# Filling TensorE's waits between cross-attention and experts with products of constants

## The chip, the core and the metric

The kernel runs on one core of a Trainium2 chip. A core has TensorE (matrix products; it also transposes, by a product with the identity), VectorE, ScalarE, GpSimd (POOL in the tables) and SyncE, which issues the DMAs. Each runs its own list of instructions in order, and they wait for each other on semaphores. The time is the device time of one execution, in microseconds (us); lower is better. In the tables of the profile PE is TensorE's products, PEld its weight loads, DVE is VectorE, ACT is ScalarE, PEclk the granted share of TensorE's clock: 1.00 is 2.4 GHz, 0.50 is 1.2 GHz.

## What is computed

Two decoder layers over x of shape (2, 512, 128) with a context of (2, 77, 128). Each layer is self-attention, cross-attention to the context, and a layer of experts, each on layer-normed input and added to x. The change lies in the first layer, between its second and third line:

```python
x = x + _L0_attn_ref(_layernorm(x), ...)              # causal, one softmax over the whole matrix
x = x + _L0_xattn_ref(_layernorm(x), ctx_1024, ...)   # one head, 77 context rows
x = x + _L0_ffn_ref(_layernorm(x), ...)               # experts
x = x + _L1_attn_ref(_layernorm(x), ...)
x = x + _L1_xattn_ref(_layernorm(x), ctx_1024, ...)
x = x + _L1_ffn_ref(_layernorm(x), ...)

def _L0_ffn_ref(x, Ws, bs, W1, b1, W2, b2):           # 1024 tokens, 8 experts, k = 128 tokens each
    route_prob = softmax(xf @ Ws + bs, axis=-1).T
    route_vals, routes = top_k(route_prob, k)         # each expert takes its 128 best tokens
    xin = xf[routes]
    h = gelu(einsum('ekd,edf->ekf', xin, W1) + b1[:, None, :])
    out = (einsum('ekf,efd->ekd', h, W2) + b2[:, None, :]) * route_vals[..., None]
    return zeros((N, D)).at[routes.reshape(-1)].add(out.reshape(-1, D))
```

## The kernel before

The kernel is written by hand, engine by engine, with explicit semaphores; there is no scheduler. The order of each engine's work is the order of its code. P = 128 rows make a tile, x is 8 tiles (2 blocks of 4). PSUM has 8 banks of 512 f32 columns, `ps[:, bank, :]`. Nearly all products go through the helper `mm` (L1534), so that line stands for many kinds of product and the tiles tell them apart. An f32 product of 128 columns appears as two instructions.

TensorE's work in the stretch in question, in its order:

- `context0(1)`: the cross-attention's context products of block 1 (8 instructions, vx and cat_mem). VectorE adds their result to x (L842), takes the norm's statistics (L716, L719, L722), GpSimd the root (L563), VectorE applies it (L729).
- `values_x()`: the second layer's cross-attention values (4 products, 8 instructions), wanted only at the first expert.
- `weights_T(0, ...)` (L1653): 3 transposes of the second layer's attention weights wn, copied out by ScalarE (L1265, L1267). There are 8 such groups, one for each pair of heads; SyncE loads the next weights when a group is out.
- `norm_T(4)`, `norm_T(5)` (L1546): 4 transposes each of the normed tokens of block 0 and 1, copied out by ScalarE (L1218).
- the router's products: 16 instructions of 8 columns (ws and xnT) into bank 7, then a softmax on VectorE and ScalarE (L860 to L875), which also writes each probability 16 times over.
- 8 transposes of these probabilities (L1742), copied out by ScalarE in two halves (L1301).
- the search for the least probability that each expert still takes, bit by bit in 8 steps (`SHIFTS`, 4 bits each). In a step VectorE counts for 16 trial values at once (`hits`, L885), makes a flag (L889), TensorE sums the flags with one product of one column (`same_e`, `flag`), VectorE turns the sum to a digit (L894) and to the next trials (L898). Behind its product in steps 1 to 7 TensorE does one more `weights_T`.
- the transpose of the least values (L1752) and 9 products for the ranks among the picked tokens (`before`, `ones`, `picks`), from which VectorE makes slots (L915 to L927), and the selection matrices of expert 0: `sel` (L937, 8 tiles) and `gated` (L942, 8 tiles).
- `gather(0, 0)`: 16 instructions (sel_mem and xn) that pick the tokens of expert 0, then 8 transposes of `gated` (L1785); then the experts, each gathering for the one behind it.

The bf16 constants `ident16` (128 x 128 identity) and `later16` (128 x 128) are made by GpSimd at the start; `later16` is the causal mask of the first layer.

Of the kernel before, what the change touches and what calls it, by code (L numbers as in the profile page):

```python
# [17 lines left out]
B, S, D, P = 2, 512, 128, 128  # L18
TB = S // P
# [41 lines left out]
def piece_of(U):  # L61

    if 12 <= U < 28:
        return divmod(U - 12, 4)
    if 29 <= U:
        return divmod(U - 13, 4)
    return None, None
# [16 lines left out]
def piece_in(f):  # L84

    return divmod(FEED[f], 4) if f in FEED else (None, None)
# [26 lines left out]
def decoder(nc, x_in, ctx_in, a0_wq, a0_bq, a0_wk, a0_bk, a0_wv, a0_bv, x0_wq, x0_bq, x0_wk, x0_bk, x0_wv,  # L113
# [5 lines left out]
    with ExitStack() as held:  # L119
        def sb(name, shape, dt=f32):  # L120
            return held.enter_context(nc.sbuf_tensor(name, shape, dt))
# [4 lines left out]
        ps = held.enter_context(nc.psum_tensor("ps", [P, 8, 512], f32))  # L126

        def tiles(bank, width=P):

            return ps[:, bank, 0:TB * width].rearrange("p (t n) -> p t n", n=width)  # L130
# [165 lines left out]
        ident16 = sb("ident16", [P, P], bf16)  # L296
# [3 lines left out]
        later16 = sb("later16", [P, P], bf16)  # L300
# [87 lines left out]
        def bias_row(name, width=P, at=0):  # L388
            return row[0:1, ROW[name] + at:ROW[name] + at + width]
# [1142 lines left out]
        def _(pe):  # L1532
            def mm(dst, lhsT, rhs, start=True, stop=True, shared=False):
                return pe.matmul(dst, lhsT, rhs, start=start, stop=stop, skip_group_check=shared)  # L1534
# [14 lines left out]
            def tokens(b):  # L1549
                return xnT[:, b * S:(b + 1) * S]  # L1550

            def tile(a, t):
                return a[:, t * P:(t + 1) * P]
# [94 lines left out]
            def weights_T(g, bank, *free):  # L1648
                for signal, count in free:
                    pe.wait_ge(signal, count)  # L1650
                pe.wait_ge(in_a1[g % 2], 24 * (g - g % 2) + 48)
                for k in range(3):
                    last = pe.transpose(tiles(bank)[:, k, :], wn[g % 2][:, k, :], ident[:, :])  # L1653
                last.then_inc(wT_ps, 1)
                return ((wT_ready, 2 * g + 2),)
# [16 lines left out]


            pe.wait_ge(sums_read, 2)
            def queries0(b):
                pe.wait_ge(xnT_ready, 3 + b)
                mm(ps[:, b, :], w_x0q[:, 0, :], tokens(b)).then_inc(qx_ps, 1)
# [8 lines left out]
            def values_x():  # L1686
                pe.wait_ge(qx_ready, 2)
                for b in range(B):
                    vo = ps[0:NC, 1, b * D:(b + 1) * D]
                    mm(vo, ctxT[:, b, :], w_x1T[:, 2, :], stop=False)  # L1690
                    last = mm(vo, ones[0:1, 0:NC], bias_row("x1_bv"), start=False)
                last.then_inc(vc_ps, 1)
# [7 lines left out]
            def weights_T0(b):  # L1700
                pe.wait_ge(px_ready, b + 1)
                for t in range(TB):
                    last = pe.transpose(tiles(5 + b)[0:NC, t, :], px[b][:, t, :], ident[:, :])
                last.then_inc(pxT_ps, 1)

            def context0(b):
                pe.wait_ge(pxT_ready, b + 1)
                for t in range(TB):
                    last = mm(tiles(2 + b)[:, t, :], pxT[b][:, t, :], vx[:, b, :])
                last.then_inc(ox_ps, 1)  # L1710

            norm_T(2)
            queries0(0)
            turn_wo(1, 1)
            pe.wait_ge(kvx_ready, 2)
# [3 lines left out]
            keys()  # L1719
            pe.wait_ge(woT_ready, 2)  # L1720
            queries0(1)
            weights_T0(0)
            scores_x0(1)
            context0(0)
            weights_T0(1)
            context0(1)
            values_x()
            pe.wait_ge(kc_ready, 1)
            weights_T(0, W_BANKS[0])


            pe.wait_ge(in_ws, 16)
# [2 lines left out]
            for b in range(B):  # L1735
                pe.wait_ge(xnT_ready, 5 + b)
                for t in range(b * TB, (b + 1) * TB):
                    last = mm(ps[:, 7, t * E:(t + 1) * E], tile(xnT, t), ws[:, :])
            last.then_inc(lg_ps, 1)
            pe.wait_ge(prob16_ready, 1)  # L1740
            for t in range(NT):
                last = pe.transpose(tiles(t // TB)[:, t % TB, :], prob16[:, t, :], ident[:, :])  # L1742
                if t % TB == TB - 1:
                    last.then_inc(probT_ps, 1)

            for k in range(len(SHIFTS)):
                pe.wait_ge(flag_ready, k + 1)
                mm(ps[:, 7, 64:65], same_e16[:, :], flag16[:, :]).then_inc(digit_ps, 1)
                if k + 1 < NP:
                    weights_T(k + 1, W_BANKS[k + 1], (wT_ready, 2 * k), (probT_ready, 2))  # L1750
            pe.wait_ge(least_ready, 1)
            pe.transpose(ps[:, 7, 0:P], trial[:, 0:1].bitcast(f32).to_broadcast([P, P]), ident[:, :])\  # L1752
                .then_inc(least_ps, 1)
# [3 lines left out]
            for c in range(NT):  # L1757
                last = mm(rk[:, :, c + 1:, :], ones16[:, :],
                          picks[:, :, c:c + 1, :].to_broadcast([P, 2, NT - c, E]), start=False,
                          shared=True)  # L1760
            last.then_inc(ranks_ps, 1)


            def scatter(e, q):
# [219 lines left out]
            for U in range(NU):  # L1984
                n, r = piece_of(U)
# [134 lines left out]
            for f in range(FC * E + 4 * E):  # L2120
                n, r = piece_in(f)
# [71 lines left out]
```

## Time and profile before

| | us |
|---|---|
| median of three runs | 667.51 (666.34 to 667.77) |
| the profiled execution | 668.07 |
| its span, first to last instruction | 666.4 |
| TensorE's products busy | 562.4 (84% of the span) |
| TensorE's weight loads busy | 456.6 (69%) |
| VectorE busy | 431.8 (65%) |
| ScalarE busy | 285.5 (43%) |
| GpSimd busy | 205.6 (31%) |
| mean granted clock of TensorE | 0.939 |

The 1.7 us between the profiled execution's time and its span lie around the program's instructions. The shares are means over the whole program; what a change in one stage is worth is read from that stage alone. A product's duration in the tables goes from its start to its modelled end and holds some latency, so products in a row overlap: how fast they follow each other is seen from their starts. The times in the tables count from the span's start.

### The profile page before, as it was taken

The numbers are of one execution on the slowest core, as the hardware profiler recorded it, in microseconds if no ns is written. First come the engines' busy times: TensorE is split into PE (matmuls) and PEld (weight loads), VectorE is DVE, ScalarE is ACT, GpSimd is POOL, SyncE is SP. The second block draws the span as 40 slices with busy tenths as digits, with TensorE's granted clock in tenths as the row PEclk, the third lists the DMA queues.
The fourth block names the chain that finished last, engine by engine and source line by source line (L and its number), as shares of the span: only waits on it lengthen the run. The fifth ranks groups of instructions, "written<-read, shape, count | busy, mean of one in ns | idle before, by whom it ended". The sixth has DMA issues, their size and how long they took to land.

```text
span 666.4 us, 12162 instructions
## 1 busy us (share of the span) xinstructions
PE 562.4 (84%) x4071; PEld 456.6 (69%) x4071; DVE 431.8 (65%) x2336; ACT 285.5 (43%) x687; POOL 205.6 (31%) x193
## 2 busy tenths in 40 slices
PE   5876469996889888989988789679889989989897
PEld 3655269984566556776665557567778878988897
DVE  2664867713443588757756887557778687994533
ACT  2332223223665666656634466324444543322221
POOL 3017000000433365544433554442443341221000
PEclk9995569996999999999988899789999999999999
DMA  5100203220000000000000000031111100000000
GB/s 154 43 0 14 60 0 97 64 80 0 1 2 1 1 1 2 1 1 1 1 1 1 0 1 1 1 96 48 48 49 49 48 0 1 17 1 1 9 1 9
DMA packets 22603, 15.18 MB, mean 23 GB/s; under 512 B 1472, under 2 KB 20364, under 8 KB 22541
## 3 DMA queue, kind: packets, MB, share of 16 engines
q1 hardware_dynamic: 22541, 14.40, 7.3%
q8 instruction: 33, 0.54, 0.3%
q14 instruction: 29, 0.24, 0.1%
HBM read 13.88 MB, written 0.52 MB: 22 GB/s over the span
## 4 chain that ended last, share of the span: by engine, by line
PE 53%; DVE 24%; ACT 11%; issue 8%; POOL 3%; DMA 0%; DVEq 0%; ACTq 0%; POOLq 0%
PE ps L1534 45%; DVE wk L1051 5%; DVE nmax L987 4%; DVE top L1041 3%; ACT w_mem L1356 3%; PE ps L1875 2%; ACT cat_mem L1340 2%; DVE sel_mem L1166 2%; DVE hits L885 2%; ACT pr L1356 2%; PE ps L1937 1%; PE ps L1785 1%; DVE xn L1014 1%; POOL w_lo L674 1%; PE ps L2050 1%
## 5 line engine op out<-in xcount | busy, mean ns | idle before, releaser
L987 DVE TENSOR_REDUCE nmax<-ps 128x2 f32<-128x256 f32 (+1 forms) x64 | 51.2, 820 | 57.3 <-PE ps L1534 57.3
L1166 DVE TENSOR_TENSOR sel_mem<-gr,ps 128x512 f32<-128x512 f32 x64 | 43.7, 687 | 63.5 <-ACT gr L1484 61.7
L1534 PE MATMUL ps<-fd,sel_mem 128*128 128x128 f32 x512 | 70.3, 280 | 12.3 <-DVE sel_mem L1166 12.3
L1051 DVE MATCH_REPLACE8 wk<-top,wk 128x77 f32<-128x77 f32 x384 | 80.6, 224 | 0.0
L610 POOL TENSOR_TENSOR w_mem<-w_mem,rinv 128x256 f32<-128x256 f32 (+3 forms) x44 | 53.1, 1218 | 84.6 <-DVE rinv L993 84.3
L1534 PEld LDWEIGHTS ps<-fd,sel_mem 128*128 128x128 f32 x512 | 62.8, 191 | 18.8 <-DVE sel_mem L1166 17.4
L1534 PE MATMUL ps<-x_hi,w_hi 128*128 128x256 f32 (+1 forms) x192 | 64.1, 356 | 5.1 <-POOL w_lo L674 3.0
L1534 PE MATMUL ps<-cat_mem 64*128 64x512 f32 (+7 forms) x272 | 53.9, 476 | 10.5 <-ACT cat_mem L1340 10.5
L1484 ACT ACTIVATE gr<-ps 128x512 f32<-128x512 f32 x64 | 37.9, 592 | 54.6 <-PE ps L1534 54.5
L1041 DVE MAX8 top<-wk 128x8 f32<-128x77 f32 x384 | 58.0, 224 | 0.0
L1534 PE MATMUL ps<-x_hi,w_lo 128*128 128x256 f32 (+1 forms) x192 | 57.9, 324 | 0.0
L1356 ACT ACTIVATE w_mem<-ps,nmax 128x128 f32<-128x128 f32 (+3 forms) x88 | 44.4, 518 | 17.7 <-DVE nmax L987 17.5
L639 POOL TENSOR_SCALAR wk<-wk 128x616 f32<-128x616 f32 x16 | 28.0, 1751 | 66.4 <-DVEq L1055 66.2
L563 POOL TENSOR_TENSOR rstd<-var_eps,minus_half 128x4 f32<-128x4 f32 x8 | 8.2, 1022 | 128.8 <-DVE var_eps L722 128.7
L1534 PEld LDWEIGHTS ps<-x_hi,w_hi 128*128 128x128 f32 x192 | 36.8, 191 | 8.0 <-POOL w_lo L674 3.7
L1534 PE MATMUL ps<-x_lo,w_hi 128*128 128x256 f32 (+1 forms) x192 | 41.3, 324 | 0.0
L1534 PEld LDWEIGHTS ps<-x_hi,w_lo 128*128 128x128 f32 x192 | 37.0, 192 | 1.8
L1534 PEld LDWEIGHTS ps<-cat_mem 64*128 64x128 f32 (+1 forms) x272 | 20.9, 190 | 24.8 <-ACT cat_mem L1340 14.1
L1534 PE MATMUL ps<-xnT,wT 128*128 128x256 f32 x128 | 36.4, 411 | 1.7 <-ACT xnT L1218 0.7
L610 POOL TENSOR_TENSOR pr<-pr,rinv 128x768 f32<-128x768 f32 (+3 forms) x20 | 26.7, 1341 | 31.0 <-DVE rinv L993 30.8
L1405 ACT ACTIVATE sel_mem<-ps 77x512 f32<-77x512 f32 x32 | 18.9, 590 | 36.9 <-PE ps L1937 36.8
L1534 PEld LDWEIGHTS ps<-x_lo,w_hi 128*128 128x128 f32 x192 | 30.2, 193 | 3.1 <-POOL x_lo L679 0.3
(270 smaller groups left out, 1252.2 us busy)
## 6 DMA issues: line engine op xcount, KB each, us to landing
w_mem<-in_L_ffn_W_dram SPq DMA_DIRECT2D x16, 256.0 KB, 3.2
fn<-in_L_ffn_Wg_dram SPq DMA_DIRECT2D x8, 256.0 KB, 3.0
fn<-in_L_ffn_Wu_dram SPq DMA_DIRECT2D x8, 256.0 KB, 3.4
fn<-in_L_ffn_Wd_dram SPq DMA_DIRECT2D x8, 256.0 KB, 4.0
x<-in_x_dram SPq DMA_DIRECT2D x2, 256.0 KB, 3.2
wo_sb<-in_L_attn_w_o_dram SPq DMA_DIRECT2D x1, 512.0 KB, 3.6
wn<-in_L_attn_w_q_dram SPq DMA_DIRECT2D x8, 64.0 KB, 1.9
wn<-in_L_attn_w_k_dram SPq DMA_DIRECT2D x8, 64.0 KB, 2.0
```

The lines of the kernel that those rows point to most:

```text
L610: pool.tensor_tensor(pr[s][:, :, at:at + n], pr[s][:, :, at:at + n], rinv[:, i % 8, :].unsqueeze(2).to_broadcast([P, 2, n]), ALU.mult)\
L639: pool.tensor_scalar(wk[q][:, :, :, :], wk[q][:, :, :, :], NEG, None, ALU.is_le)\
L885: dve.tensor_scalar(hits[:, :], probT[:, :], trial[:, 0:1].bitcast(f32), None, ALU.is_ge, ALU.add, accum_out=count[:, k:k + 1])\
L987: dve.tensor_reduce(nmax[:, i % 8, :], ps[:, 2 * s:2 * s + 2, at:at + (c + 1) * P], X, ALU.max, negate=True).then_inc(nmax_ready, 1)
L1041: dve.max(top[q][:, t, h, 8 * r:8 * r + 8], src[:, t, h, :]).then_inc(top_step, 1)
L1051: dve.match_replace(wk[q][:, t, h, :], top[q][:, t, h, 8 * r:8 * r + 8], src[:, t, h, :], GONE).then_inc(top_step, 1)
L1166: dve.tensor_tensor(hg[s][:, :], gr[s][:, :], ps[:, 2 * s + 1, :], ALU.mult)\
L1340: act.activation(qk_place(j), ps[:, bank, :].rearrange("p (w n) -> p w n", w=2), ACT.Copy)\
L1356: act.activation(pr[U % 3][:, h, at:at + (c + 1) * P], ps[:, 2 * s + h, at:at + (c + 1) * P], ACT.Exp, bias=nmax[:, i % 8, h:h + 1], accum ...
L1405: act.activation(pkT[t][:, :, :], tiles(bank)[0:NC], ACT.Copy).then_inc(pkT_ready, 1)
L1484: act.activation(gr[j % 2][:, :], ps[:, 2 * (j % 2), :], ACT.Relu).then_inc(gr_ready, 1)
L1534: return pe.matmul(dst, lhsT, rhs, start=start, stop=stop, skip_group_check=shared)
```

## The change

A helper `keep_busy(bank, n)` issues n products of the identity `ident16` with `later16`, repeated 4 times to 512 columns, into a bank of PSUM. They have no semaphore, neither a wait nor an increment, and nobody reads what they write. It is called at seven places in TensorE's code: 3 products ahead of `values_x`, 8 behind the first `weights_T`, 10 behind the router's products, 7 behind the transposes of the probabilities, 4 in each of 7 search steps, 12 behind the ranks. That makes 68. No other engine's code is touched.

```diff
--- before.py
+++ after.py
@@ -1672,6 +1672,11 @@
 
 
             pe.wait_ge(sums_read, 2)
+            def keep_busy(bank, n):
+
+                for _ in range(n):
+                    mm(ps[:, bank, :], ident16[:, :], later16[:, :].unsqueeze(1).to_broadcast([P, TB, P]))
+
             def queries0(b):
                 pe.wait_ge(xnT_ready, 3 + b)
                 mm(ps[:, b, :], w_x0q[:, 0, :], tokens(b)).then_inc(qx_ps, 1)
@@ -1724,9 +1729,11 @@
             context0(0)
             weights_T0(1)
             context0(1)
+            keep_busy(7, 3)
             values_x()
             pe.wait_ge(kc_ready, 1)
             weights_T(0, W_BANKS[0])
+            keep_busy(7, 8)
 
 
             pe.wait_ge(in_ws, 16)
@@ -1737,17 +1744,20 @@
                 for t in range(b * TB, (b + 1) * TB):
                     last = mm(ps[:, 7, t * E:(t + 1) * E], tile(xnT, t), ws[:, :])
             last.then_inc(lg_ps, 1)
+            keep_busy(6, 10)
             pe.wait_ge(prob16_ready, 1)
             for t in range(NT):
                 last = pe.transpose(tiles(t // TB)[:, t % TB, :], prob16[:, t, :], ident[:, :])
                 if t % TB == TB - 1:
                     last.then_inc(probT_ps, 1)
 
+            keep_busy(6, 7)
             for k in range(len(SHIFTS)):
                 pe.wait_ge(flag_ready, k + 1)
                 mm(ps[:, 7, 64:65], same_e16[:, :], flag16[:, :]).then_inc(digit_ps, 1)
                 if k + 1 < NP:
                     weights_T(k + 1, W_BANKS[k + 1], (wT_ready, 2 * k), (probT_ready, 2))
+                    keep_busy(6, 4)
             pe.wait_ge(least_ready, 1)
             pe.transpose(ps[:, 7, 0:P], trial[:, 0:1].bitcast(f32).to_broadcast([P, P]), ident[:, :])\
                 .then_inc(least_ps, 1)
@@ -1759,6 +1769,7 @@
                           picks[:, :, c:c + 1, :].to_broadcast([P, 2, NT - c, E]), start=False,
                           shared=True)
             last.then_inc(ranks_ps, 1)
+            keep_busy(5, 12)
 
 
             def scatter(e, q):
```

TensorE's order behind `context0(1)`, where `vx,cat_mem` is the context, `w_x1T,ctxT` and `row,ones` are values_x, `ident,wn` is `weights_T`, `ident,xn` is `norm_T(4)`, and `later,ident` the added product (- before, + changed; line numbers move by the added lines):

```order
 L1534 MATMUL ps<-vx,cat_mem 128x128 [waits pxT_ready]
 L1534 MATMUL ps<-vx,cat_mem 128x128 x3
+L1534 MATMUL ps<-later,ident 128x512 x3
 L1534 MATMUL ps<-w_x1T,ctxT 77x128 [waits qx_ready]
 L1534 MATMUL ps<-row,ones 77x128
...
 L1653 MATMUL ps<-ident,wn 128x128 [waits in_a10,kc_ready]
 L1653 MATMUL ps<-ident,wn 128x128 x2
+L1534 MATMUL ps<-later,ident 128x512 x8
 L1546 MATMUL ps<-ident,xn 128x128 [waits xnT_ready,xn_ready,in_ws]
 L1546 MATMUL ps<-ident,xn 128x128 x3
```

Eleven products now stand between the context of block 1 and `norm_T(4)`, with values_x and one `weights_T` among them.

TensorE's order from the router's products (`ws,xnT`) over the transposes of the probabilities (`ident,sel_mem`) to the first search step (`flag,same_e`):

```order
 L1534 MATMUL ps<-ws,xnT 128x8 x3
-L1742 MATMUL ps<-ident,sel_mem 128x128 [waits prob16_ready]
-L1742 MATMUL ps<-ident,sel_mem 128x128 x7
+L1534 MATMUL ps<-later,ident 128x512 x10
+L1750 MATMUL ps<-ident,sel_mem 128x128 [waits prob16_ready]
+L1750 MATMUL ps<-ident,sel_mem 128x128 x7
+L1534 MATMUL ps<-later,ident 128x512 x7
 L1534 MATMUL ps<-flag,same_e 128x1 [waits flag_ready]
 L1653 MATMUL ps<-ident,wn 128x128 [waits in_a11,probT_ready,wT_ready]
 L1653 MATMUL ps<-ident,wn 128x128 x2
+L1534 MATMUL ps<-later,ident 128x512 x4
 L1534 MATMUL ps<-flag,same_e 128x1 [waits flag_ready]
```

The wait for the probabilities now has 10 products ahead of it, the first flag 7, and each later flag 4 behind the three transposes.

TensorE's order from the ranks (`picks,ones`) to the gather of expert 0 (`sel_mem,xn`):

```order
 L1534 MATMUL ps<-picks,ones 128x2x16
 L1534 MATMUL ps<-picks,ones 128x2x8
+L1534 MATMUL ps<-later,ident 128x512 x12
 L1534 MATMUL ps<-sel_mem,xn 128x128 [waits wT_ready,in_b2,sel_ready,vh_ready,xnT_ready]
 L1534 MATMUL ps<-sel_mem,xn 128x128 x7
```

The gather waits for the selection as before, with 12 products ahead of that wait.

## Rows read from the trace of the kernel before

**Rows 1.** The page, granted TensorE clock in tenths, 40 equal slices of the span.

```profile
PEclk9995569996999999999988899789999999999999
```

**Rows 2.** Busy time of each engine in stretches of the span, with granted clock.

```profile
core 0: us, PE busy (x) PEld busy (x) DVE busy (x) ACT busy (x) POOL busy (x), PEclk, DMA share, GB/s
46.00:49.30 3.30, 1.91 (x15) 1.49 (x15) 3.17 (x14) 1.05 (x2) 0.00 (x0) 1.00 0.00 0
49.40:54.00 4.60, 4.19 (x17) 2.57 (x15) 4.00 (x20) 0.81 (x4) 1.75 (x2) 0.50 0.00 0
54.00:60.00 6.00, 5.42 (x24) 4.95 (x24) 1.45 (x6) 1.38 (x3) 6.00 (x10) 0.50 0.14 38
60.00:88.80 28.80, 10.21 (x47) 6.56 (x47) 20.86 (x74) 5.31 (x17) 5.28 (x8) 0.50 0.12 34
88.80:93.70 4.90, 4.79 (x22) 4.82 (x23) 2.02 (x8) 0.28 (x1) 0.00 (x0) 0.50 0.00 0
93.80:97.00 3.20, 1.74 (x15) 1.55 (x14) 2.84 (x12) 2.81 (x6) 0.00 (x0) 1.00 0.00 0
97.00:141.00 44.00, 44.00 (x371) 42.12 (x370) 29.09 (x115) 12.57 (x38) 0.00 (x0) 1.00 0.32 91
```

**Rows 3.** TensorE in order of time: start, us, engine, line, tiles, count, idle before.

```profile
48.81 1.61 PE L1534 MATMUL ps<-vx,cat_mem 77*128 77x128 f32 x8 [0.68 <-ACT cat_mem L1257]
...
52.69 0.90 PE L1653 MATMUL ps<-ident,wn 128*128 128x128 f32 x3
54.30 1.09 PE L1546 MATMUL ps<-ident,xn 128*128 128x128 f32 x4 [0.71 <-issue]
...
56.49 3.42 PE L1534 MATMUL ps<-ws,xnT 128*128 128x8 f32 x16
62.84 1.97 PE L1742 MATMUL ps<-ident,sel_mem 128*128 128x128 f32 x8 [2.94 <-DVE sel_mem L875]
67.12 0.18 PE L1534 MATMUL ps<-flag,same_e 128*128 128x1 bf16 x1 [2.31 <-DVE flag L889]
67.22 0.87 PE L1653 MATMUL ps<-ident,wn 128*128 128x128 f32 x3
69.40 0.19 PE L1534 MATMUL ps<-flag,same_e 128*128 128x1 bf16 x1 [1.30 <-DVE flag L889]
...
83.90 0.47 PE L1752 MATMUL ps<-ident,trial 128*128 128x128 f32 x1 [0.63 <-DVE trial L904]
...
88.91 3.75 PE L1534 MATMUL ps<-sel_mem,xn 128*128 128x128 f32 x16 [3.10 <-DVE sel_mem L937]
92.46 1.66 PE L1785 MATMUL ps<-ident,cat_mem 128*128 128x128 f32 x8
...
96.47 2.05 PE L1534 MATMUL ps<-sel_mem,xn 128*128 128x128 f32 x16 [1.46 <-DVE sel_mem L937]
98.52 1.10 PE L1785 MATMUL ps<-ident,cat_mem 128*128 128x128 f32 x8
```

**Rows 4.** The chain that ended last: start us, us, what.

```profile
67.35 0.17 DVE digit L894
...
85.03 0.80 PE ps L1534 x9
```

**Rows 5.** TensorE in order of time, second layer, products at either clock level.

```profile
156.03 3.78 PE L1534 MATMUL ps<-xnT,wT 128*128 128x256 f32 x8 [0.69 <-ACT xnT L1218]
...
445.33 0.63 PE L1534 MATMUL ps<-x_hi,w_lo 128*128 128x512 f32 x1
445.76 0.63 PE L1534 MATMUL ps<-x_hi,w_hi 128*128 128x512 f32 x1
...
455.05 0.39 PE L1534 MATMUL ps<-x_hi,w_lo 128*128 128x512 f32 x1
455.27 0.39 PE L1534 MATMUL ps<-x_hi,w_hi 128*128 128x512 f32 x1
```

**Rows 6.** VectorE in order of time, the gated selection of expert 0.

```profile
88.68 2.13 DVE L942 TENSOR_SCALAR cat_mem<-slots,slot,prob 128x128 f32<-128x128 f32 x8
```

## The prediction

> **What bounds the kernel now.** The page was read first. Of the 40 slices of 16.7 us, TensorE's granted clock is down in slices 4 to 6 and once more near slice 10; apart from that it is 7 to 9 tenths [rows 1]. Slices 4 to 6 are 50 to 100 us, and the change lies there. The table of stretches comes next [rows 2]: from 49.4 to 93.7 us the clock is at 0.50 (1.2 GHz), before and behind it at 1.00 (2.4 GHz). TensorE is busy there for 24.6 of some 44 us. The third view is TensorE in order of time [rows 3], with its idle time ahead of each group and who ended it: 2.94 us for L875 (the probabilities), 2.31 and then seven times 1.3 us for L889 (the flag of a search step), 3.10 us for L937 (the first expert's selection). So TensorE is seldom the limit here, but each of these others waits for it in turn. The chain of waits [rows 4] runs through eight context products (1.61 us), a turn (a transpose group) of the normed tokens (1.09), the router's products (3.42), the turn of the probabilities (1.97), eight products of one column (some 0.19 each), 0.47 + 0.80 us for least value and ranks, and at the end gather and turn of expert 0 (88.91 to 94.12). All of these run at 1.2 GHz. What TensorE does for others at half speed is 1.6 + 1.1 + 3.4 + 2.0 + 1.5 + 1.3 + 5.2 = 16.1 us of the section; nothing else can get shorter, since the change touches no other engine.
>
> **What a product costs.** The added product streams 512 columns of bf16. No such product is in the trace. The nearest rows are one-pass products of 512 columns in the last stage: their starts are 0.43 us apart at the low level (445.33, 445.76) and 0.22 to 0.24 at the high one (455.05, 455.27, and two more behind) [rows 5]. The other bound is the two-pass product of the router, 8 columns wide, 3.42 us for 16 or 0.21 each at the low level [rows 3]; it is narrower by far, so I take 0.43 and 0.22. All 68 would be 29 us at the low level and 15 at the high one; which it is decides the case. They have no semaphore and write banks that nobody reads, so they cost something only where TensorE is late for its next wait.
>
> **Part 1, the 3 and the 8 products (50 to 60 us).** The clock fell at about 49.4 us, ahead of the end of context0(1), so ahead of the first added product. In the 3.3 us before that, TensorE was busy for 1.91 [rows 2]. Nothing of the change comes earlier, so I expect the same fall, and the 3 products cost 3 x 0.43 = 1.3 us. They are ahead of values_x, which nobody awaits soon. The first weights_T, which ends near 53.5 us now (started at 52.69, 0.90 us with its latency [rows 3]), then ends at 54.8; the 8 products would end at 54.8 + 3.4 = 58.2 at the low level. norm_T(4), behind them, now starts at 54.30, as soon as L729 has its tokens. All of the chain's later work is behind it, so this is a delay of up to 3.9 us. When does the clock rise? In this trace it rose at 93.7, when TensorE had worked on wide products and turns without a gap since 88.91 (4.8 us), and a second time, after slice 10, out of products that begin at 156.03 [rows 1, 2, 3, 5]. It did not rise from 54 to 60 us, at 5.42 of 6 us busy with turns and 8-column products. The new row of work without a gap starts at 48.8 us, and from 54.8 it is wide products and turns only; I expect the rise in the course of the 8 products or of the two turns behind them, at 56 to 59.6 us. With five of the 8 at the low level and three at the high one they end near 57.6. Behind it, at the high level, two turns, two copies of ScalarE (0.6 each) and eight router products follow: 0.45 + 0.1 + 0.6 + 0.6 + 8 x 0.11 + 0.1 = 2.75 us. The 0.11 is half of the 0.21 seen, as the 512-column products' starts halve, and four turns at 0.11 are the 0.45. The router is done at 60.4 instead of 59.9: **0.5 us lost**. Ends of this term: 3.9 lost, if the rise comes behind the router; 2.0 gained, if the fall at 49.4 doesn't come.
>
> **Part 2, the 10 and the 7 products, and 4 in each search step (60 to 84 us).** The 10 take 2.2 us at the high level, while VectorE and ScalarE make the probabilities for 2.94 us [rows 3]: hidden. At the low level they are 4.3 and cost 1.4. The turn of the probabilities is 8 turns. Such a group took 1.66 us at 92.46 (mostly low) and 1.10 at 98.52 (high); 1.97 becomes 1.10, and since ScalarE's first copy then lies under it, the search starts **0.85 earlier**. The 7 products: 1.5 us beside 2.31 us of idle; 3.0 at the low level, 0.7 late. In a search step, TensorE does one product of one column, three turns (0.87, from 0.10 behind it) and is idle for 1.30 of 2.28 us (67.12 to 69.40). Added are 4 x 0.22 = 0.86 at the high level: 0.1 + 0.4 + 0.86 = 1.4 of 2.2 us, hidden with 0.8 to spare. At the low level 0.1 + 0.7 + 1.7 = 2.5: 0.25 late in each of seven steps, so 1.7 for all. The gain of a step is only the product of one column, 0.23 us from its start to VectorE's next operation at 67.35 [rows 4]; how much of it follows the clock no row shows, between 0 and 0.1; I take 0.08, half of the product's own 0.19 less a part that is latency: 8 x 0.08 = **0.6 earlier** (ends 0 and 0.8).
>
> **Part 3, the 12 products, and what is behind them (84 to 94 us).** The least value's turn goes from 0.47 to 0.29 and the ranks from 0.80 to 0.40: **0.6 earlier** (the first by the one-shape ratio 1.10 to 1.97, the second by half). The 12 products are 2.6 us at the high level, under VectorE's 3.10 us: hidden; at the low level 5.1, so 2.0 late. The gather of expert 0, 3.75 us, is 2.05 for expert 1 at the high level; but its turn waits for L942, whose last operation ends 1.90 us behind the gather's start (90.81 less 88.91) [rows 3, 6], so gather and turn take some 2.0 + 1.1 = 3.1 instead of 5.2: **2.1 earlier**. From 97 us on TensorE is busy without a gap to 141 [rows 2], each expert behind the one before, so what arrives early at 94 us is kept.
>
> **The sum.** -0.5 + 0.85 + 0.6 + 0.6 + 2.1 = 3.65 us. I take 0.5 off for the clock dropping once in the search (two or three steps at 0.35). That leaves 3.15: the profiled execution's 668.07 becomes 664.9. The median of the three runs, 667.51, is 0.56 below that execution; the forecast is set against it: 667.51 - 3.1 = **664.4 us**.
>
> **Rivals.** First, **the clock never falls at 49.4** or rises at once: part 1 gains 2.0 (router done at 57.9), parts 2 and 3 4.15: 6.2 us, 661.3. For it: the fall came late in a mostly busy stretch, and its moment need not be the same in each execution. Against: the 1.4 us of idle ahead of it stay as they are.
> Second, **the clock goes up and down**, and gains and losses cancel. In a search step 0.8 us of idle still follow 1.4 us of work. For it: at 46 to 49.3 us TensorE was busy 1.91 of 3.30 us and the clock fell; against: from 93.8 to 97 us it was busy 1.74 of 3.20 and the clock stayed [rows 2]. The two rows are equally busy, so this step is the least certain. Half of the seven steps at the low level cost 3.5 x 0.35 = 1.2 us, and the 12 products begun at that level 2.0, whose rise then still serves the gather: 3.65 - 1.2 - 2.0 = 0.4 gained, 667.1, no change. The Trainium skill speaks for this rival: "TensorE: Matmul & The Clock Gate", section "A second HAM failure mode: psum-queue depth-cycling", tells of a kernel whose short idle times between groups of products made the clock go back and forth, with time lost at each turn. By that rule the sum is this rival's; this trace bears it out at 46 to 49.3 us and not at 93.8 to 97.
> Third, **slower**: the filler is paid at the low level. If the rise comes only behind the router, norm_T(4) is 3.9 us late and the router no faster; the 10 products are then 1.4 late on top: 5.3. If the clock then holds, 4.15 come back, +1.2 us. If it drops once more before the 12 products, 2.0 and two or three search steps (0.9) are lost as well: +4.1, 671.6; in between, some +2.5, 670.0. It decides at the rise: behind 60 us there is nothing left that outweighs part 1. For it: 54 to 60 us stayed low although 90% busy.
> Last, the filler could do nothing to the clock at all. Then all is paid low: 3.9 + 1.4 + 0.7 + 1.7 + 2.0 = 9.7 us, 677. Against it stand both rises out of dense products [rows 3, 5].
>
> **How the numbers follow.** The sum's own case (1.3 to 5 us gained) has 0.48, the first rival 0.14, cancelling 0.20, slower 0.16, no effect on the clock 0.02. A measurement of this kernel can tell some 0.2% (1.3 us) from no change: faster 0.62, within 0.20, slower 0.18. The range holds the sum's case, cancelling, most of the first rival and the nearer part of slower: 661.0 to 669.5.
>
> **What would show it.** In the changed trace: the clock's fall, still at about 49.4; its rise at 56 to 59.6; the router's last product at 60.4; the search's step 2.2 us instead of 2.28, with an idle time of TensorE near 0.8; the ranks at 0.4; expert 0's gather near 2 us; the turn behind it finished near 91. The forecast is wrong if the products of part 1 run at the low level to their end, or if the 12 products reach beyond L937's operations.

## The result, and the profile after

| | before | changed |
|---|---|---|
| median of 20 executions, us | 667.72 (665.93 to 668.86) | 664.01 (662.03 to 669.6) |
| ratio, with its 95% interval | 1 | 0.9957 (0.9941 to 0.9973) |
| the profiled execution / its span, us | 668.07 / 666.4 | 667.03 / 665.2 |
| mean granted clock of that execution | 0.939 | 0.962 |

The kernel became 3.7 us faster at the median (forecast 3.1). Its executions spread more than those of before, in groups: 3 at 662.0 to 662.1, 12 at 663.8 to 664.3, 5 at 667.0 to 669.6. The mean granted clock goes with it: 0.964 to 0.969 in the first 15, 0.956 to 0.962 in the last 5. The profiled execution is one of the last five, and so is that of a repetition further down (669.37). So both traces of the changed kernel show an unlucky execution, and none shows the median one.

The page's clock line of the changed kernel, which answers to [rows 1]:

```profile
PEclk9996999996999999999988899789999999999999
```

The stretches of the span, by the same view as [rows 2] (busy time of each engine, granted clock ahead of the DMA share):

```profile
44.90:48.10 3.20, 2.01 (x16) 1.58 (x15) 2.62 (x10) 0.91 (x2) 0.00 (x0) 1.00 0.00 0
48.20:54.00 5.80, 5.70 (x20) 3.69 (x21) 4.66 (x25) 0.05 (x1) 1.79 (x2) 0.50 0.00 0
54.00:58.30 4.30, 4.30 (x13) 2.11 (x14) 1.35 (x5) 0.99 (x4) 4.30 (x8) 0.50 0.18 51
58.40:61.80 3.40, 3.15 (x27) 2.67 (x26) 0.28 (x2) 1.08 (x2) 3.40 (x6) 1.00 0.01 3
61.90:65.20 3.30, 3.30 (x9) 1.23 (x8) 1.79 (x8) 0.26 (x1) 3.30 (x5) 0.50 0.00 0
65.30:92.80 27.50, 19.36 (x119) 11.05 (x118) 20.49 (x72) 5.23 (x17) 0.00 (x0) 1.00 0.13 37
```

The clock still falls at 48 us, before the first added product. It rises at 58.4, falls again from 61.8 to 65.2, behind the router's narrow products, and then stays up over the search, the ranks, the gather and the experts. Before, all of this was at 0.50. The low time in this stretch is 10.2 + 3.4 us instead of 44.4.

TensorE in order of time in the changed kernel (start, duration, idle time ahead in brackets), which answers to [rows 3]:

```profile
48.30 2.08 PE L1534 MATMUL ps<-vx,cat_mem 77*128 77x128 f32 x8 [0.68 <-ACT cat_mem L1257]
50.17 1.49 PE L1534 MATMUL ps<-later,ident 128*128 128x512 bf16 x3
...
54.62 3.62 PE L1534 MATMUL ps<-later,ident 128*128 128x512 bf16 x8
58.03 1.22 PE L1546 MATMUL ps<-ident,xn 128*128 128x128 f32 x8
...
59.50 1.95 PE L1534 MATMUL ps<-ws,xnT 128*128 128x8 f32 x16 [0.25 <-ACT xnT L1218]
61.31 3.97 PE L1534 MATMUL ps<-later,ident 128*128 128x512 bf16 x10
65.07 1.11 PE L1750 MATMUL ps<-ident,sel_mem 128*128 128x128 f32 x8
66.02 1.67 PE L1534 MATMUL ps<-later,ident 128*128 128x512 bf16 x7
68.55 0.18 PE L1534 MATMUL ps<-flag,same_e 128*128 128x1 bf16 x1 [0.85 <-DVE flag L889]
68.65 0.52 PE L1653 MATMUL ps<-ident,wn 128*128 128x128 f32 x3
69.00 1.03 PE L1534 MATMUL ps<-later,ident 128*128 128x512 bf16 x4
70.82 0.18 PE L1534 MATMUL ps<-flag,same_e 128*128 128x1 bf16 x1 [0.79 <-DVE flag L889]
...
85.23 0.32 PE L1762 MATMUL ps<-ident,trial 128*128 128x128 f32 x1 [0.64 <-DVE trial L904]
...
86.57 2.75 PE L1534 MATMUL ps<-later,ident 128*128 128x512 bf16 x12
89.81 2.02 PE L1534 MATMUL ps<-sel_mem,xn 128*128 128x128 f32 x16 [0.49 <-DVE sel_mem L937]
91.77 1.09 PE L1796 MATMUL ps<-ident,cat_mem 128*128 128x128 f32 x8
```

The 8 products took 3.6 us, all at the low level, and `norm_T(4)` starts at 58.03, when its tokens had long been there. The 10 products took 3.97 us, since the clock fell 0.5 us behind their start and most of them ran low, and no idle time is left ahead of the turn of the probabilities: they cost something there. The 7, the 4s and the 12 lie in waits that still end idle (0.85, 0.79 and 0.49 us left). The router, the turn of the probabilities and the gather take some 0.55 of what they took ([rows 3]), the turn behind the gather 1.09 instead of 1.66 us.

Since the place of this stretch in the span varies from execution to execution (the mark lies at 47.7 to 49.1 us), the traces are compared from one mark, the start of the context product of block 1, to the start of the first expert's first product, by the stages between. "Rest" is from there to the end of the span. Each number is a difference of two starts (or ends) in the trace. The last column says how long behind the first expert's start the granted clock first falls in the rest.

| traced execution | to router's end | to first flag product | 8th flag product | gather's start | first expert | section | rest | fall in the rest |
|---|---|---|---|---|---|---|---|---|
| before | 11.1 | 7.2 | 16.0 | 5.8 | 5.0 | 45.1 | 572.4 | 57.8 |
| changed | 13.2 | 7.1 | 15.9 | 5.4 | 2.9 | 44.4 | 572.5 | 57.9 |
| changed, again | 13.0 | 6.3 | 15.9 | 6.4 | 2.7 | 44.3 | 574.5 | 58.7 |
| thin | 11.6 | 7.2 | 16.0 | 5.8 | 4.5 | 45.1 | 573.0 | 60.7 |
| no_first | 10.7 | 8.2 | 15.9 | 6.4 | 2.7 | 43.8 | 572.6 | 57.9 |
| only_first | 13.0 | 7.1 | 15.9 | 5.8 | 4.1 | 46.0 | 576.2 | 60.2 |
| only_last | 10.7 | 7.2 | 15.9 | 7.1 | 2.7 | 43.6 | 573.9 | 58.2 |
| no_search | 8.7 | 6.2 | 15.9 | 7.0 | 2.7 | 40.5 | 572.7 | 58.1 |
| tail | 11.6 | 6.6 | 15.9 | 5.4 | 2.9 | 42.3 | 573.0 | 60.7 |
| early | 8.7 | 6.2 | 15.9 | 6.4 | 2.7 | 39.9 | 574.3 | 58.4 |
| early_again | 8.7 | 6.2 | 15.9 | 7.6 | 2.7 | 41.0 | 574.5 | 58.7 |
| early_tail | 8.7 | 6.2 | 16.1 | 5.4 | 2.9 | 39.3 | 575.7 | 60.0 |
| dense | 8.7 | 6.2 | 15.9 | 5.4 | 2.9 | 39.1 | 575.7 | 59.8 |
| second_layer | 8.7 | 6.2 | 15.9 | 5.4 | 2.9 | 39.1 | 572.9 | 70.9 |

### The profile page after: what moved, and what is told of

Same layout as the page of the kernel before. It is cut to its first block, busy times and chain, and to the rows that moved or that the text cites. A ratio compares the mean times of both kernels' runs of the same rounds, so it can differ in the third digit from the quotient of the medians.

```text
span 665.2 us, 12298 instructions
## 1 busy us (share of the span) xinstructions
PE 572.2 (86%) x4139; PEld 457.1 (69%) x4139; DVE 431.5 (65%) x2336; ACT 285.7 (43%) x687; POOL 205.8 (31%) x193
## 4 chain that ended last, share of the span: by engine, by line
PE 54%; DVE 24%; ACT 11%; issue 7%; POOL 3%; DMA 0%; DVEq 0%; ACTq 0%; POOLq 0%
PE ps L1534 46%; DVE wk L1051 5%; DVE nmax L987 4%; DVE top L1041 3%; ACT w_mem L1356 3%; PE ps L1886 2%; ACT cat_mem L1340 2%; DVE sel_mem L1166 2%; DVE hits L885 2%; ACT pr L1356 2%; PE ps L1948 1%; PE ps L1796 1%; DVE xn L1014 1%; POOL w_lo L674 1%; PE ps L2061 1%
## 5 line engine op out<-in xcount | busy, mean ns | idle before, releaser
L1534 PE MATMUL ps<-x_hi,w_lo 128*128 128x256 f32 (+1 forms) x192 | 57.9, 324 | 0.0
```

## The experiments

Theory: the filler earns only through the clock, and it is paid where it runs at the low level. Rivals: work of any kind on TensorE is enough; the gain is the work of one part alone; the spread is unrelated noise. Diffs are against the changed kernel. Medians of before are those of the same batch: 667.66 for again, thin, no_first and early; 667.58 for only_last, no_search, tail and early_tail; 667.45 for early_again, dense and second_layer; 667.82 for only_first. A ratio is taken over the executions of a batch and need not be that of the medians.

**again.** The changed kernel, unchanged.

> The changed kernel once more, for more executions and a second trace. Theory: the clock is granted by what TensorE did before, and the moments at which it can change fall differently in each execution, so the times lie in groups: 662 where the clock rises early in the 8 products, 664 in most, 667 where it rises late or falls again. Expected median 664.0, in this trace a rise between 55 and 59 us and no fall from there to 94 us. Rival: the spread of 662 to 670 is noise unrelated to the clock in this section; then a 664 execution has the same section as the profiled one of 667.

Median 664.01 (8 executions, 662.05 to 669.37), ratio 0.9935 (0.9913 to 0.9956). Again three groups: one execution at 662, five at 663.7 to 664.2, two above 668. The rise came at 59.6, a little later than expected, and there was a fall, at 86.9. In this kernel's trace the 12 products run at the low level and reach past the selection, with no idle time ahead of the gather:

```profile
54.68 3.62 PE L1534 MATMUL ps<-later,ident 128*128 128x512 bf16 x8
...
86.16 4.44 PE L1534 MATMUL ps<-later,ident 128*128 128x512 bf16 x12
90.43 1.95 PE L1534 MATMUL ps<-sel_mem,xn 128*128 128x128 f32 x16
```

The same 12 took 2.75 us in the first trace and 4.44 in this one. The part "to gather's start" is 5.4 there and 6.4 here. The same code, then, pays for one part in one execution and for another in the next, each time where the clock was low. The rival isn't settled for the groups, since no execution near 664 was traced: both traces are of the slow group, with sections of 44.4 and 44.3 us, and of the 2.3 us between them 2.0 lie in the rest.

**thin.** The products at their places, 8 columns wide.

```diff
-                    mm(ps[:, bank, :], ident16[:, :], later16[:, :].unsqueeze(1).to_broadcast([P, TB, P]))
+                    mm(ps[:, bank, 0:8], ident16[:, :], later16[:, 0:8])
```

> The same 68 products at the same places, each of 8 columns instead of 512 wide. Theory (the clock): such products leave the array as idle as before, the clock stays at 0.5 from 49 to 93 us, and 68 short products cost nothing in waits: 667.7 us, no change against before. Rival (it is enough that TensorE has instructions to do): 664 as the changed kernel.

667.34 (12 executions), ratio 0.9998 (0.9979 to 1.0018): no change, as the clock theory had it. One stretch, and in order of time the 8 products and the turn behind them, in this kernel:

```profile
49.00:92.00 43.00, 25.01 (x171) 21.50 (x171) 28.27 (x104) 7.50 (x23) 13.06 (x18) 0.50 0.10 29
```

```profile
53.54 0.40 PE L1534 MATMUL ps<-later,ident 128*128 128x8 bf16 x8
54.28 1.09 PE L1546 MATMUL ps<-ident,xn 128*128 128x128 f32 x4 [0.34 <-issue]
```

TensorE has all its additional instructions, the clock stays at 0.50 from 49 to 92 us, and `norm_T(4)` isn't held. Instructions by themselves do nothing; the wide ones raise the clock. It also rules out that the placement alone (order, banks) brings the gain.

**no_first.** Without the 3 and the 8 products.

```diff
-            keep_busy(7, 3)
...
-            keep_busy(7, 8)
```

> The change without its 3 and its 8 products ahead of the router. Theory: nothing delays the router (done at 59.9 us, low clock); the 10 products then start low and cost up to 1.4 us ahead of the turn of the probabilities, which makes up some 0.4; the clock rises there, and ranks, gather and turn keep their gain of 2.5: about 1.5 to 2 us faster than before, 666.0. If part 1 is where the loss of the changed kernel lies, this one is never slower than 667; if part 1 is needed for the gain, it is no better than 667.5.

667.73 (12 executions, 665.8 to 673.17), ratio 1.001 (0.9989 to 1.003): as slow as before, 1.7 above what was expected. Its traced execution is one of its two fastest (665.81): section 43.8, with the 10 products at the low level (4.43 us) and a rise at 64 us as expected, and the 12 low again (4.34 us), which was not. Why ten of the others are 1.6 to 7.4 us slower no trace shows. What stands is that the gain isn't there without part 1, though part 1 by itself only loses (next).

**only_first.** Only the 3 and the 8.

```diff
-            keep_busy(6, 10)
...
-            keep_busy(6, 7)
...
-                    keep_busy(6, 4)
...
-            keep_busy(5, 12)
```

> Only the 3 and the 8 products ahead of the router, the other 57 left out. Theory: the first part raises the clock (at 56 to 60 us) but earns nothing by itself: the router is done some 0.5 to 1.5 us late or as before, the clock falls again in the wait for the probabilities or in the search, and ranks, gather and turn run at the low level: 667.5 to 669, no faster than before. Rival (part 1 alone carries the gain, since without it there was none): 665 or less.

671.35 (11 executions, 662.88 to 675.32), ratio 1.0029 (1.0001 to 1.0057): slower, and more so at the median (3.5 us) than expected. In this kernel's trace the clock is up for 3.4 us only:

```profile
49.40:59.50 10.10, 10.10 (x35) 5.90 (x34) 5.42 (x24) 1.23 (x5) 7.16 (x10) 0.50 0.08 22
59.60:62.90 3.30, 2.24 (x19) 1.91 (x17) 0.79 (x3) 0.96 (x3) 3.30 (x6) 1.00 0.01 2
63.00:93.60 30.60, 13.06 (x60) 9.44 (x61) 22.02 (x78) 5.10 (x17) 2.45 (x3) 0.50 0.11 32
```

The router is 1.9 us late, and search and ranks are no faster. Only gather and turn are 0.9 shorter, as the clock rises at 93.7, within them. The section is 46.0, 0.9 more than before. So part 1 is an outlay that only the later parts pay back. The remaining 3.8 us of this execution lie in the rest (576.2): there the second layer's start has a second fall that before doesn't have, at 168.8 us.

**only_last.** Only the 12 (the other five of the six calls removed).

> The kernel before with only the 12 products behind the ranks. Theory: the clock is low there; they take 5.1 us beside a wait of 3.1, so the gather starts 2.0 late, but at the high level or nearly, where gather and turn take 3.1 instead of 5.2: within 0.5 us of before, 667.6. Rival (the clock rises early in the 12): up to 1.5 us faster, 666.2.

668.35 (10 executions), ratio 1.0013 (0.9999 to 1.0027): no gain. This kernel's trace, from the 12 on:

```profile
84.17 4.68 PE L1534 MATMUL ps<-later,ident 128*128 128x512 bf16 x12
88.69 1.95 PE L1534 MATMUL ps<-sel_mem,xn 128*128 128x128 f32 x16
```

They start low, make the gather 1.3 us late, and give 2.4 us back in gather and turn (2.7 instead of 5.0 to the first expert). Here the section is 1.6 us shorter than before in the one trace, 0.4 of it ahead of the products; the median doesn't show it.

**no_search.** Without the 4 products in the seven steps.

```diff
-                    keep_busy(6, 4)
```

> The changed kernel without the 4 products in each of seven search steps. Theory: the clock falls in the search (TensorE then has 0.6 us of work in 2.28), the search itself loses nothing measurable (a step was 2.28 us at the low level without filler and 2.27 at the high level with it), the 12 products run at the low level, 2 us late, and gather and turn at the high one: 1.0 to 1.5 us slower than the changed kernel, 665.3. Rival (the step's product gains from the clock as the prediction had it, 0.08 each): another 0.6, 665.9.

666.97 (10 executions, 662.91 to 669.32), ratio 0.9981 (0.9961 to 1.0): 3.0 us of the changed kernel's 3.7 are gone at the median, twice as much as expected, and 1.6 by the ratios (0.9981 against 0.9957). The traced execution is the fastest of the ten. This kernel's stretch of the search, and the 12 behind it:

```profile
64.70:85.10 20.40, 10.76 (x44) 5.67 (x45) 16.08 (x61) 3.31 (x12) 0.00 (x0) 0.50 0.17 48
```

```profile
81.46 4.55 PE L1534 MATMUL ps<-later,ident 128*128 128x512 bf16 x12
85.84 1.95 PE L1534 MATMUL ps<-sel_mem,xn 128*128 128x128 f32 x16
```

The search takes 15.9 us at the low level without filler and 15.9 at the high one with it: the 4s bring nothing in the search. They carry the clock across it, so that the 12 can start at the high level (7.0 against 5.4 us from the last flag to the gather, 1.6 us). By chance this execution also had no fall at 49 us, and its router is done 8.7 us behind the mark instead of 11.1: the first rival's case of the prediction, 2.4 us.

**early.** Three more products ahead of each of the two waits before the first fall.

```diff
             context0(0)
+            keep_busy(7, 3)
             weights_T0(1)
+            keep_busy(7, 3)
             context0(1)
```

> The changed kernel with 3 more products ahead of each of TensorE's two waits before the clock falls (ahead of the turn and of the context product of block 1, gaps of 0.7 us at 46.7 and 48.1 us). Theory: the fall near 49 us comes from these gaps; filled, the clock stays up, part 1 costs nothing, the router is done 2 us earlier: 661.5 us, no group at 667. Rival (the fall has another cause, or the wait behind context0 is enough for it): 664 as the changed kernel, or 0.5 to 1.5 more for six products at the low level.

663.88 (5 executions, 663.53 to 665.63), ratio 0.9943 (0.9922 to 0.9965). The mechanism is as expected, the time is 2.4 us above it. This kernel's trace:

```profile
46.83 0.81 PE L1534 MATMUL ps<-later,ident 128*128 128x512 bf16 x3
47.68 1.16 PE L1534 MATMUL ps<-vx,cat_mem 77*128 77x128 f32 x8
...
51.13 1.89 PE L1534 MATMUL ps<-later,ident 128*128 128x512 bf16 x8
...
54.51 1.91 PE L1534 MATMUL ps<-ws,xnT 128*128 128x8 f32 x16
...
80.60 4.44 PE L1534 MATMUL ps<-later,ident 128*128 128x512 bf16 x12
```

The fall near 49 us is gone, the 8 take 1.9 us instead of 3.6, the router is done 2.4 us earlier than before. Of the nine traces with the two waits of 0.7 us unfilled, eight fell here (48.2 to 50.6 us) and one didn't (no_search); of the five with both filled (early, early_again, early_tail, dense, second_layer) none did. So the two waits bring the fall, if not every time. But the clock now falls at 81.1, behind the search, and the 12 are paid low. And the rest is 1.9 us longer.

**early_again.** The same kernel.

> The kernel with 3 more products in each of the two waits before the first fall, once more, since it had 5 executions. Theory: between the start of the context product and the first expert's products it took 39.9 us in its trace (before 45.2, the changed kernel 44.3 and 44.4), and no execution was above 665.7: median 663.9 again, and again no group at 667 to 670, so a mean of some 0.5 us under the changed kernel's 664.7 (28 executions). Rival (luck of five): a group at 667 or above appears in a quarter of the executions.

664.38 (6 executions, 663.05 to 666.18), ratio 0.9951 (0.9936 to 0.9966). Over both, 11 executions, mean 664.28, none above 666.2; of the changed kernel's 28, seven are above 667, mean 664.74. That the early filler takes the slow group away is possible, but not shown: with 7 in 28, eleven without one happen by chance in 4 of 100 (in 8 of 100, if the share is that of all 39 executions), and the median over all executions is 664.0 for both kernels. Its section was 41.0 us, 1.1 more than in the first trace, as the fall behind the search lasted longer (80.4 to 87.2) and the 12 ran low from end to end:

```profile
82.35 5.15 PE L1534 MATMUL ps<-later,ident 128*128 128x512 bf16 x12
```

**tail.** The changed kernel with three products in each of the two waits behind the search.

```diff
+            keep_busy(5, 3)
             pe.wait_ge(least_ready, 1)
...
+            keep_busy(5, 3)
             pe.wait_ge(picks_ready, 2)
```

> The changed kernel with 3 more products behind the last search step's product and 3 behind the least value's turn, where TensorE has two waits of 0.8 and 0.66 us with nothing in them. Theory: in the second trace of the changed kernel the clock fell at 86.92, behind these waits, and the 12 products took 4.4 us instead of 2.75, 1.3 us past the selection; filled, that fall goes away: 0.5 to 1.3 us less at the median, 663.0, still with a group near 667 from part 1. Rival: the fall comes from the search steps' 0.8 us waits, then no difference, 664.0.

666.2 (12 executions, 662.54 to 668.09), ratio 0.9967 (0.9947 to 0.9986): not better than the changed kernel, if anything worse; the expectation missed by 3. Its trace is the one in which the rise fell into the 8 products:

```profile
54.71 2.69 PE L1534 MATMUL ps<-later,ident 128*128 128x512 bf16 x8
57.23 1.04 PE L1546 MATMUL ps<-ident,xn 128*128 128x128 f32 x8
...
85.06 2.75 PE L1534 MATMUL ps<-later,ident 128*128 128x512 bf16 x12
```

This is part 1 as the prediction drew it: the 8 partly low, `norm_T(4)` at 57.2, router 0.5 us late, and the section 2.8 us shorter. The 12 ran high. The mechanism expected held over the traces, though the median doesn't show it: with the 4s in the search and nothing in these two waits, the clock fell close behind the search in four traces of five (at 80.4 to 86.9 us in again, no_first, early and early_again; not in the changed kernel's first), and the gather then started 6.4 to 7.6 us behind the last flag. With the waits filled (tail, early_tail, dense, second_layer) it fell in none of four, and the gather started after 5.4.

**early_tail.** Both additions.

> Both additions: 3 products in each of the two waits before the first fall, and 3 in each of the two waits behind the search. Theory: the clock stays at 1.0 from the first rise to the end of the first layer's experts; early alone gave 663.9 with the 12 products at the low level (4.44 us instead of 2.75, gather at 84.87 instead of 83.9); so 661.5 to 662.5 at the median, no execution above 664 but for the start's own variation. Rival (the clock falls somewhere in the search instead): 663.9.

665.02 (6 executions, 662.73 to 665.8), ratio 0.9951 (0.9933 to 0.997). That is 2.5 to 3.5 us above what was expected. The section is 39.3 us, 5.9 less than before, close to the 6.2 of the prediction's first rival; but the rest is 575.7, 3.3 us more than before. The clock fell once in the search (66.0 to 69.4), which cost 0.2 us.

**dense.** The same with 6 instead of 4 products in a search step.

```diff
-                    keep_busy(6, 4)
+                    keep_busy(6, 6)
```

> Both additions (3 products in each of the two waits before the fall and of the two behind the search), and 6 products instead of 4 in each search step. At the high level a step then holds 0.1 + 0.4 + 1.3 = 1.8 us of work in 2.27, at the low one 0.1 + 0.7 + 2.6 = 3.4, so 1.1 us late. In the trace with 4 the clock fell once in the search, at 65.97. Theory (the remaining falls come from the 0.8 us left idle in a step): no fall left, 662.5 at the median. Rival (falls happen anyway and cost more): 666.

663.26 (12 executions, 661.8 to 666.19), ratio 0.9951 (0.9934 to 0.9968), the same ratio as early_tail's. One stretch of this kernel:

```profile
44.00:146.00 102.00, 91.12 (x668) 72.73 (x668) 66.42 (x257) 26.37 (x76) 13.88 (x19) 1.00 0.18 51
```

No fall is left from 44 to 146 us. The section is 39.1. Again the rest is 575.7.

**second_layer.** Both additions, 20 products behind the last expert's scatter, 3 behind the next norm's turn.

```diff
             scatter(E - 1, 1)
+            keep_busy(2, 20)
...
             norm_T(6)
+            keep_busy(2, 3)
```

> Both additions, and 20 products behind the last expert's scatter, where TensorE waits 4.6 us for the second layer's first norm, and 3 behind that norm's turn. In the trace before the clock is low from 151.8 to 162.0 and the first projections take 6.9 us from 156.03. Theory: they take 3.6 and the turn 0.66 instead of 1.09, so 3 to 3.7 us less than with both additions alone (665.0, 6 executions): 661.5. Rival (the wait behind is a different one, or the time is given back in later stages): 664 or more.

662.08 (6 executions, 658.07 to 663.72), ratio 0.9918 (0.9894 to 0.9942): the best of all, 5.4 us under before and 1.9 under the changed kernel. This kernel at the place where before has [rows 5]'s 3.78 us:

```profile
143.65 4.48 PE L1534 MATMUL ps<-later,ident 128*128 128x512 bf16 x20
148.43 0.63 PE L1546 MATMUL ps<-ident,xn 128*128 128x128 f32 x4 [0.30 <-issue]
...
149.75 1.99 PE L1534 MATMUL ps<-xnT,wT 128*128 128x256 f32 x8
```

The projections are at full clock. The section is 39.1 us as in dense, and the rest is 572.9, 2.8 less than in dense and early_tail, near the 3 to 3.7 expected, though no less than before's 572.4: the fall at 333.1 lasts 6.8 us, its counterpart before 3.4, and one at 490.1 (3.4 us) before doesn't have.

## Why the prediction came out as it did, point by point

**The clock's fall at 49.4 and the rise at 56 to 59.6.** Held: falls at 48.2 and 49.4, rises at 58.4 and 59.6 in the two traces, 56.3 in tail.

**Part 1, 0.5 us lost.** Held in tail (11.6 against 11.1). In both traces of the changed kernel the rise came behind the 8 products, and 2.1 and 1.9 us were lost. Of the 2.1, 0.5 is the earlier fall's: thin, whose clock fell at the same place (48.3), has 11.6 with nothing held up. The prediction named products of part 1 that run low to their end as a sign that it is wrong, and both traces show it, so its step "five of the 8 at the low level and three at the high one" failed in them: the term is 1.6 to 1.9 us there. The other end, 2.0 gained without a fall, measured 2.4 (early, no_search).

**Part 2.** The turn of the probabilities gave what was said: 0.9 us to the first flag product in the second trace, where the 10 were high; in the first, where the clock fell at 61.8 in them, 0.1. That fall stood in no step of the prediction for this place. **The term of the sum that failed in every trace is the search's**, "8 x 0.08 = 0.6 earlier": from the first to the eighth flag product it is 15.9 against 16.0 us, 0.1 us. The product of one column takes 0.18 us at 2.4 GHz as at 1.2 [rows 3]; VectorE's next operation starts 0.23 us behind it before [rows 4] and 0.21 in the changed kernel.

**Part 3.** The ranks and the least value gave 0.4, not 0.6: the ranks went from 0.80 to 0.52 us, not 0.40. The 12 were hidden at the high level (0.49 us of idle left). At the low one they cost 1.0 in again (6.4 against 5.4), where the clock was low for 3.4 of their 4.4 us, and 2.2 in early_again, where it was low throughout; 2.0 was said. In again they reached beyond the selection, the prediction's other sign of being wrong. Gather and turn: 5.0 to 2.9, so 2.15 us against 2.1 said.

**The sum.** 3.65 less 0.5 for one drop. With the rise in the 8 products the section measured 2.8 us shorter (tail), near the forecast's 3.1, but made up otherwise: 0.5 of the search, 0.2 of the ranks and 0.2 of the turn of the probabilities are missing, and the 0.5 for a drop wasn't needed. In the two traces of the changed kernel it was 0.7 and 0.9 shorter. The median's 3.7 us is more than either, and no trace of an execution at 664 exists. Two sources are open to it: no fall at 49 us in some (as in no_search's trace), and a rise within the 8. Fewer falls in the rest find no support: no trace has less low time there than before's 37.5 us, or a shorter rest. So the median came near the forecast, but that it did so by the sum's own path is not shown; in tail gains that are missing and a drop that didn't come offset each other, which is luck.

**The rivals.** All of them happened, in different executions: no fall at 49 us (no_search's trace), a clock that goes up and down (61.8, and 86.9 in again), and filler paid at the low level (the 8 in both traces of the changed kernel; by time, five of its 20 executions are within 0.7 us of before's median or above it). The prediction took them for alternatives of the kernel; they are alternatives of an execution. The page "TensorE: Matmul & The Clock Gate" of the Trainium skill, section "A second HAM failure mode: psum-queue depth-cycling", tells of the clock going back and forth with short idle times between groups. The traces agree in the fall behind two waits of 0.7 us, which filling removed. In the search they mostly don't: with 4 products a step, 0.8 us idle, the clock fell there in one (early_tail) of eight traces that entered it at the high level, and with 6 it didn't in the one there is.

**The rest.** From the first expert to the end it is 572.4 to 576.2 us in code that (but for second_layer) nobody changed. The table's last column orders it. Where the clock first falls 57.8 to 58.1 us behind the first expert's start (before, changed, no_first, no_search), the rest is 572.4 to 572.7; at 58.2 to 58.7 (only_last, early, again, early_again) it is 573.9 to 574.5; at 59.8 to 60.2 (dense, early_tail, only_first), where a second fall follows near 161 or 169 us, it is 575.7 to 576.2; at 60.7 (thin, tail) 573.0. The differences arise where the falls differ. So one wait of VectorE for TensorE in the second layer is 1.3 us longer in again than before. The clock is low there from 342.9 to 346.3 us before, and from 339.5 to 346.3 in again:

```profile
339.50:342.80 3.30, 0.79 (x2) 0.30 (x2) 2.84 (x25) 3.24 (x7) 3.02 (x3) 1.00 0.00 0
348.32 0.42 DVE L1021 TENSOR_TENSOR x<-x,ps 128x256 f32<-128x256 f32 x1 [5.99 <-PE ps L1534]
```

That is before, and this again:

```profile
339.50:346.30 6.80, 6.25 (x24) 5.35 (x25) 0.85 (x9) 1.33 (x2) 1.11 (x1) 0.50 0.00 0
347.64 0.42 DVE L1021 TENSOR_TENSOR x<-x,ps 128x256 f32<-128x256 f32 x1 [7.29 <-PE ps L1534]
```

An early arrival by itself doesn't lengthen the rest: no_search arrives 4.7 us earlier than before and has before's falls and 572.7, only_first arrives later than before and has 576.2, and the changed kernel's own two traces lie in two groups.

**What is left open.** Gains of 4 to 6 us in the section came out as 2.6 to 4.2 at the median in early, early_again, early_tail and dense. Four traces of them are too few to say whether such kernels meet the longer rests more often or drew badly. Why tail's median is above the changed kernel's isn't settled either, nor which of the falls make up the groups of the changed kernel's times.

## What to carry to other kernels

Filler products paid only where they were wide. They are cheapest where they keep the clock up: put them into the waits ahead of the fall, even short ones, since behind the fall each costs double (0.43 against 0.22 us) and delays what is queued behind it. By the traces that is worth 3 us and more of this section (39.9 and 41.0 in early against 44.3 and 44.4); the medians of a few executions don't tell it from the changed kernel, which brings the clock up late. Cover the whole way to the stage that gains; a part of the chain alone gave nothing or lost (no_first, only_last: no gain; only_first: slower). What gains is wide work of TensorE that others wait for (here gather and turn, 5.0 to 2.9 us); a chain of one-column products doesn't. And take several traces, and the granted clock of each execution, as a single one may be the unlucky one.

## What the runs showed that was not expected

- One kernel's executions, on one core, lie in groups up to 7 us apart, though nothing in the code differs, and their mean granted clock goes with them (0.969 at 662, 0.956 to 0.962 from 667 on). The moments at which the clock changed differ between two traces of the same code: rise at 58.4 or 59.6, a second fall at 61.8 or at 86.9. Behind the first expert, in code that is the same, the place of the falls goes with differences of up to 3.8 us.
- The clock fell though TensorE was 63% busy by its records just before (2.01 of 3.20 us), and didn't fall from 46 to 81 us in early.
- 68 products of 8 columns left the clock at 0.50 with TensorE's records busy for 25.0 of 43 us.
- A one-column product takes 0.18 us at both levels.
